# Starting the state-space scans of the text unit ahead of the retention mixer, with the mixer's pieces placed between the scans

### Which function is being tuned?

```python
# mixer over the image rows (1024 x 64), one batch element per core
q, k, v = x @ Wq + bq, x @ Wk + bk, x @ Wv + bv
y = ((d_gamma * (q @ k.T)) @ v) @ Wo + bo
h = where(y >= 0, y, prelu_a * y)
h = concatenate([h, txt])                       # 1536 x 64
h = h + fwd(layernorm(h)) + flip(bwd(flip(layernorm(h))))
# fwd, bwd: rmsnorm, in_proj, causal conv, silu, then for each of 128 channels x 16 states
#   delta = softplus(dt @ dt_w.T + dt_b);  s = exp(delta * A) * s + delta * B * xc;  y = sum(s * C) + xc * D
#   out = (y * silu(z)) @ out_proj.T + residual
h = h + ffn(layernorm(h))                       # router picks the upper half of the rows
```

### What was edited?

- The mixer's pieces 0 and 1 stay ahead of the scans; pieces 2 to 7 are placed at pairs 0 to 3, 6 and 7 of the text unit, with their scores in the two du banks.
- The weights come in one pack for each direction, backward first; the text rows come first in the other queue, in a layout with 1 KB runs.
- Copies that prepare weights move from ScalarE to VectorE. The bias of the mixer's output is added by a matmul of ones; ScalarE takes the two relu parts, and VectorE joins them in one operation.
- The norm coefficients are split in two groups: those of the rms rows, and later those of the residual.
- y_part gets memory of its own, and pairs 4 and 5 of the first unit write into parts of xc and sz.
- There is code for drives on GpSimd, but its list, DRIVES, is empty: all drives are on VectorE, as before.

```diff
+DRIVES = [(), (), (), (), (), ()]
+MIX_PAIRS = {0: 2, 1: 3, 2: 4, 3: 5, 6: 6, 7: 7}
+FRONT_MIXES = 2
...
             def score(p):
-                at_least(pe, sc_mixed, p - 1)
+                at_least(pe, sc_mixed, p)
+                if p < FRONT_MIXES:
+                    to = 2
+                else:
+                    to = DU_BANK
+                    J = next(k for k, q in MIX_PAIRS.items() if q == p)
+                    pe.wait_ge(drive_done, by_vector(min(J, 6) + 2))
...
             def spread_du(J, i):
+                if J - 2 in MIX_PAIRS and J - 2 <= max(MIX_PAIRS):
+                    pe.wait_ge(sc_mixed, MIX_PAIRS[J - 2] + 1)
...
+            def relus(hh):
+                act.wait_ge(y_mm, hh + 1)
+                at_least(act, prelu, hh)
+                y = RETAINED[hh][:, 0:TC * DM].rearrange("p (t d) -> p t d", t=TC)
+                a.activation(y_neg[:, :, :], y, ACT.Relu, scale=-1.0).then_inc(relu_done, 1)
+                a.activation(y, y, ACT.Relu).then_inc(relu_done, 1)
...
+            negative_a(1)
+            nc.scalar.preload_act_table_set("silu_and_others")
             rms_rows(2)
             queries(0)
-            queries(1)
+            normed(2)
+            silu_x(0)
+            softplus(0)
+            act.wait_ge(a_done, 1)
             values()
...
             for u in range(NU):
                 for j in range(PAIRS):
...
+                    if u == 1 and j == 0:
+                        retained(1)
+                        relus(1)
                     if pair(u, j) + 2 < NU * PAIRS:
                         decays(pair(u, j) + 2)
+                    if u == 0:
+                        if j == 0:
+                            queries(1)
+                        if j == 1:
+                            retained(0)
+                            relus(0)
+                        if j == 2:
+                            rms_rows(0)
+                        if j == 4:
+                            normed(0)
+                        if j == 5:
+                            session(1)
+                            softplus(1)
+                            b_copy(1)
...
             for J in range(END):
                 u, j = divmod(J, PAIRS)
+                if J < 6:
+                    if J in MIX_PAIRS:
+                        score(MIX_PAIRS[J])
+                    if j in (3, 4, 5):
+                        keep_clock(J + 2)
+                    for i in range(2):
+                        spread_delta(J + 2, i)
+                    for i in range(2):
+                        spread_du(J + 2, i)
+                    if J in MIX_PAIRS:
+                        retain(MIX_PAIRS[J])
...
+                if J == 7:
+                    c_rows(1)
+                    retain(7)
+                    conv_z(1)
+                    for i in range(2):
+                        spread_du(8, i)
+                    for i in range(2):
+                        spread_delta(9, i)
+                    skip(0)
+                    sums(0, 2)
...
             products(0)
             for J in range(END):
                 u, j = divmod(J, PAIRS)
-                if J + 1 < END:
+                if J + 1 < END and J > 7:
                     products(J + 1)
-                scans(J)
+                scan(J, 0)
+                if J < 7:
+                    products(J + 1)
+                scan(J, 1)
+                if J in MIX_PAIRS:
+                    mix(MIX_PAIRS[J])
+                if J == 7:
+                    products(8)
+                if u == 0:
+                    if j == 3:
+                        prelus(0)
+                        norm(0)
...
-                if J == 0:
+                if J == 8:
                     prelus(1)
                     norm(1)
```

More of the change, by code:

```diff
@@ L193, in build @@
         decay_done, drive_done = sem("decay_done"), sem("drive_done")
+        u_in = [sem(f"u_spread_in{k}") for k in range(2)]
+        pool_drive, du_stored = sem("pool_drive_done"), sem("du_stored")
         scanned, part_done, state_added = sem("scanned"), sem("c_product"), sem("state_added")
@@ L237, in needs, with by_vector, by_pool, wait_drives @@
             return max(chunk_ready(x) for x in (c, other) if 0 <= x < NC)
-        TURN_BANK = {2: 5, 0: 7, 1: 7}
+        def by_vector(J):
+            return sum(1 for k in range(J) if k not in POOL_DRIVES)
+        def by_pool(J):
+            return sum(1 for k in range(J) if k in POOL_DRIVES)
+        def wait_drives(eng, J):
+            at_least(eng, drive_done, by_vector(J))
+            at_least(eng, pool_drive, by_pool(J))
         COMPARE_ORDER = [*range(TC, NT), *range(TC)]
-        PRELU_OPS, COEF_OPS, COEF3_OPS = 3, 6, 5
+        COEF_OPS, COEF3_OPS = 4, 5
         DL_BANK, DU_BANK, Y_BANK, SIDE = 0, 4, bank[6], bank[7]
+        TURN = {2: bank[5], 0: Y_BANK, 1: SIDE}
+        RETAINED = [Y_BANK, SIDE]
+        Q_BANK = [bank[0], SIDE]
+        Z_BANK = [SIDE, Y_BANK] + [SIDE] * (NU - 2)
+        X_BANK = [bank[1], Y_BANK] + [SIDE] * (NU - 2)
+        RAW_BANK = [bank[5], Y_BANK] + [SIDE] * (NU - 2)
+        B_BANK = [SIDE, Y_BANK] + [SIDE] * (NU - 2)
+        C_BANK = [SIDE, Y_BANK] + [SIDE] * (NU - 2)
         LAST_OUT = bank[5]
@@ L336, in _ @@
-                    if j == 3 and u + 1 < NU:
-                        delta_x(u + 1)
+                        for J in range(2, 4):
+                            if J in POOL_DRIVES:
+                                pool_drive_pair(J)
+                    if pair(u, j) + 4 in POOL_DRIVES:
+                        pool_drive_pair(pair(u, j) + 4)
             coefficients3(1)
@@ L718, in _ @@
             pe.wait_ge(fills, 1)
-            for _ in range(3):
+            for _ in range(WARM):
                 mm(SIDE[:, :], y_gate[:, 0:P], y_gate[:, :])
@@ L722, in _, with keys, queries @@
             pe.wait_ge(fills, 2)
-            for i in range(2):
+            def keys(i):
                 mm(bank[2 + i][:, :], W["w_kk"], x_t[:, cols(i)]).then_inc(k_mm, 1)
-                mm(bank[i][:, :], W["w_qq"], x_t[:, cols(i)]).then_inc(q_mm, 1)
+            def queries(i):
+                at_least(pe, c_copied, i)
+                mm(Q_BANK[i][:, :], W["w_qq"], x_t[:, cols(i)]).then_inc(q_mm, 1)
+            prepare_delta()
+            keys(0)
+            queries(0)
+            pe.wait_ge(bw_in, 16)
+            turn(2)
+            keys(1)
+            pe.wait_ge(k_copied, 2)
+            pe.wait_ge(q_copied, 1)
+            conv_x(0)
+            score(0)
+            raw_delta(0)
             for s in range(NI):
@@ L802, in weight_columns, with sums @@
                 last.then_inc(wcol_mm, 1)
+            def sums(lo, up):
+                for k in range(lo, up):
+                    for i in range(2):
+                        add_state(k, i)
             END = NU * PAIRS
@@ L806, in _ @@
                 u, j = divmod(J, PAIRS)
+                if J < 6:
[3 more added lines that the diff above has]
+                        keep_clock(J + 2)
+                    for i in range(2):
+                        spread_delta(J + 2, i)
+                    for i in range(2):
+                        spread_du(J + 2, i)
+                    if J in MIX_PAIRS:
+                        retain(MIX_PAIRS[J])
+                    if j == 0:
+                        queries(1)
+                    if j == 2:
+                        mixer_out(0)
+                    if j == 4:
+                        turn(0)
+                        conv_x(1)
+                    continue
+                if J == 6:
+                    score(6)
+                    raw_delta(1)
+                    retain(6)
+                    score(7)
+                    b_rows(1)
+                    for i in range(2):
+                        spread_delta(8, i)
+                    continue
+                if J == 7:
+                    c_rows(1)
+                    retain(7)
+                    conv_z(1)
+                    for i in range(2):
+                        spread_du(8, i)
+                    for i in range(2):
+                        spread_delta(9, i)
+                    skip(0)
+                    sums(0, 2)
+                    for i in range(2):
+                        spread_du(9, i)
+                    sums(2, 4)
+                    for i in range(2):
+                        spread_du(10, i)
+                    mixer_out(1)
+                    sums(4, 6)
+                    continue
                 if J + 2 < END:
@@ L948, in norm @@
                 if c < TI // CH:
[L949 removed]
+                    dve.wait_ge(prelu, c + 1)
                 else:
@@ L969, in scans @@
                 way, end = (slice(None), CH - 1) if d == 0 else (slice(None, None, -1), 0)
-                for i in range(2):
-                    o = h[d][:, 2 * j + i, :]
-                    if before is not None:
-                        dve.wait_ge(scanned, 2 * pair(before, j) + i + 1)
```

(28 more changed lines are left out.)

565 lines of the change are left out of this document (308 added, 257 removed).

### What does the profiler show before the change?

How to read it: one execution, slowest core, us unless ns; L and a number is a source line. 1 busy time by engine, 2 the same in 40 slices (tenths; PEclk the granted TensorE clock), 3 DMA queues, 4 the chain that set the end, 5 groups by cost and what they waited for, 6 DMA issues and landing times. The chain is left out here.

```text
span 278.4 us, 3286 instructions; the slowest of 8 cores (270.7 to 278.4 us)
## 1 busy us (share of the span) xinstructions
PE 248.6 (89%) x1013; PEld 93.5 (34%) x1013; DVE 210.4 (76%) x285; ACT 149.0 (54%) x244; POOL 137.3 (49%) x98
## 2 busy tenths in 40 slices
PE   7699997988788999999999999999999998387791
PEld 3442232523223333433333334333323333033350
DVE  2251480388788998999999999999999999127483
ACT  1376204124974987569743894459433544235550
POOL 3301012049575758665866586666767767502001
PEclk9968998559959999999999999999999999859595
DMA  5993000000000000000000000000000000000002
GB/s 145 272 334 127 2 0 0 1 1 0 0 2 0 0 1 2 0 0 1 2 0 0 2 0 1 0 1 2 0 2 0 0 0 1 2 0 0 0 0 59
DMA packets 4840, 6.71 MB, mean 24 GB/s; under 512 B 2292, under 2 KB 2420, under 8 KB 4824
## 3 DMA queue, kind: packets, MB, share of 16 engines
q1 hardware_dynamic: 4000, 5.51, 6.7%
q10 hardware_dynamic: 824, 1.00, 1.2%
HBM read 6.11 MB, written 0.39 MB: 23 GB/s over the span
## 5 line engine op out<-in xcount | busy, mean ns | idle before, releaser
L451 ACT ACTIVATE psum<-psum,a_neg 128x512 f32<-128x512 f32 x96 | 60.3, 658 | 61.2 <-PE psum L573 59.8
L573 PE MATMUL psum<-delta,pick 32*128 32x512 f32 x192 | 78.6, 656 | 0.0
L320 POOL TENSOR_TENSOR front<-states,c_all 128x1024 f32<-128x1024 f32 x24 | 56.4, 2352 | 38.9 <-DVE states L977 22.6
L573 PE MATMUL psum<-du,pick 32*128 32x512 f32 x192 | 67.2, 664 | 4.2 <-DVE states L960 2.4
L320 POOL TENSOR_TENSOR front<-gamma,c_all 128x1024 f32<-128x1024 f32 x24 | 56.4, 2352 | 28.8 <-DVE gamma L977 28.8
L960 DVE TENSOR_TENSOR states<-psum,b_all 128x1024 f32<-128x1024 f32 x48 | 57.8, 1204 | 14.2 <-PE psum L573 12.7
L977 DVE TENSOR_TENSOR_SCAN states<-psum,states 128x512 f32<-128x512 f32 x48 | 57.8, 1246 | 2.6 <-ACT psum L451 2.6
L977 DVE TENSOR_TENSOR_SCAN gamma<-psum,gamma,states 128x512 f32<-128x512 f32 x32 | 39.2, 1265 | 0.5 <-ACT psum L451 0.5
L573 PEld LDWEIGHTS psum<-delta,pick 32*128 32x128 f32 x192 | 24.2, 188 | 33.5 <-issue 33.2
L573 PEld LDWEIGHTS psum<-du,pick 32*128 32x128 f32 x192 | 24.8, 192 | 19.4 <-issue 19.4
L573 PE MATMUL psum<-front,ssm_weights 128*32 128x512 f32 x192 | 27.5, 624 | 2.7 <-POOL front L320 2.7
(11 more groups left out here) (113 smaller groups left out, 254.4 us busy)
## 6 DMA issues: line engine op xcount, KB each, us to landing
gamma<-in_gamma_t SPq DMA_DIRECT2D x8, 512.0 KB, 14.4
ssm_weights<-in_pack_ssm ACTq DMA_DIRECT2D x1, 708.0 KB, 12.7
front<-in_first SPq DMA_DIRECT2D x1, 504.0 KB, 5.3
ffn_weights<-in_pack_ffn SPq DMA_DIRECT2D x1, 391.5 KB, 13.0
out<-x_rms SPq DMA_DIRECT2D x1, 256.0 KB, 2.7
mix_weights<-in_pack_mix ACTq DMA_DIRECT2D x1, 128.5 KB, 8.7
resid<-in_txt ACTq DMA_DIRECT2D x1, 128.0 KB, 7.4
out<-x_rms SPq DMA_DIRECT2D x1, 128.0 KB, 2.8
```

The lines of the kernel that those rows point to most:

```text
L320: g_.tensor_tensor(y_part[:, J % 4, :, :], h[d][:, 2 * j:2 * j + 2, :], c_all[:, u % 2, :].rearrange("p (o t) -> p o t", o=1).to_broadcast ...
L451: a.activation(o[:, :], o[:, :], ACT.Exp, scale=a_neg[:, n:n + 1]).then_inc(decay_done, 1)
L573: return t_.matmul(o, lhsT, rhs, start=start, stop=stop, **kw)
```

### How long did it take before?

| | before |
|---|---|
| time, median of 3 runs | 278.48 us (276.77 to 280.12) |
| time of the profiled execution | 280.29 us |
| its span, slowest core | 278.4 us |
| spans of the eight cores | 270.7 to 278.4 us |
| PE / DVE / ACT / POOL busy | 248.6 / 210.4 / 149.0 / 137.3 us |
| granted TensorE clock, slowest core | 0.902 |

### What was predicted before the run?

It took VectorE to bound the long middle, behind a front part where it mostly waits. The second unit starting near 71 instead of 90.5 us gains 19.5, less 5 is 14.5 us: 264 us, range 257 to 271 us.

### Faster or slower?

Slower: a run takes 2.9% more time than it did.

The kernel after the change takes 286.42 us (median of 5 runs, 285.74 to 286.89) against 280.12 us before on the same chip (276.77 to 281.89): ratio 1.0289, 95% interval 1.0205 to 1.0374. It is slower by 3%. All ratios here compare only executions in which neither die ran behind the other at a lower clock, so they differ from the quotient of the medians, which are taken over all executions.

The account below looks back on a forecast made before the run.

Parts of the forecast that it names:

- The first scan at about 24 us, 32 us earlier: Front part: softplus at 17 to 18 us without the mixing, then delta, two spreads and a product before the first scan.
- Four pairs at about 6 us: First unit: drive product, score, mixing product and du spread follow one another in two du banks, 6 us instead of 3.5.
- Two pairs at 4, two at 6 and 3 us for waiting, 47 us in all; the second unit begins near 71 us: Rest of the first unit, 3 us being normalising and ScalarE's queue; second unit near 71 us instead of 90.45.
- The second unit pays about 5 us: Second unit: about 5 us lost to the second half's prelu and norm, late state sums and GpSimd's backlog.
- From the third unit on nothing changes: Third unit onward and the end part: no change in time expected.
- The way I named for a slower kernel: First unit: low TensorE clock, bank chain at 8 us a pair, ScalarE's queue stopping decays; 64 us, about 281 us whole.

### Why was the prediction wrong?

The forecast was 264 us, 14.5 us faster; measured are 286.4 us, 3% slower (ratio 1.0289).

Some words first. The scans run in six units, one for each direction and third of the rows, and a unit has eight pairs of state tiles (0 to 7). For each pair TensorE spreads delta and du over the state rows, and VectorE multiplies du by B (the drive) and scans. The entry of a unit is the chain that prepares its inputs. A piece is an eighth of the mixer. A filler is a matmul of zeros that keeps TensorE busy.

**The main cause.** The change starts the scans early by putting six of the mixer's pieces between those of the first unit. For that it reorders everything else in the first two units, and that order costs more than the early start brings. The text unit's first scan comes 28.6 us earlier (core 1: 51.5 to 22.9 us), but from there to the third unit's first scan it takes 94.6 us instead of 64.0. It is not the pieces that fill this time: with all eight of them ahead of the scans, two fillers a pair and the same order of the rest, the two units took 94.0 us and the kernel 300.3 us (the clock, 0.67 between 75 and 95 us, is at most 5 us of that by an estimate from TensorE's busy time there). With the entries of the second and third unit (mixer's output, norm, turn, convolution, silu, softplus, B, C, gate) moved to early places (and one filler a pair instead of two, and the state sums one pair earlier), it took 283.5 us and the two units 76.2. With the spreads of delta and du in turn, du one pair further ahead and the drives ahead of both scans again, it took 279.4 us and the two units 68.1. That is the time before the change, within 1%. So, with the pieces first, the order of the entries costs 17 us and that of the spreads and drives 4 us; with the new order, placing the pieces between the scans saves 14 us (300.3 against 286.4). The ends of the last scans on the slowest cores say the same with 17, 5 and 17 us (258.4, 241.6, 236.7 and, in the changed kernel, 241.8 us); the 3 us between 14 and 17 lie in its end part, 42.9 against 39.4 us. The net of the two is the loss.

The kernel that has both, the pieces between the scans and the old order of the rest, was not measured. Whether the two effects add up there is not shown, and the one run that comes near it speaks against a simple sum: see the step that failed.

**"The first scan at about 24 us, 32 us earlier": right on the early cores, 4 us off on the late ones.** It came at 22.9 to 28.1 us on the eight cores, 28.1 on the slowest. Core 4, one of the late ones, got its inputs 2 us later than core 1 (7.5 against 5.7 us to landing); TensorE, idle 2.4 us for them instead of 0.5, then ran the first projections at 1.2 GHz (granted clock 0.50; 3.78 against 1.98 us).

**"Four pairs at about 6 us" with the drive, score, mixing product and spread in one chain through the du banks: right.** Pairs 0 to 4, the four with a piece and one without, took 30.0 us on core 1; my sum has 28. With the score matmuls of the moved pieces left out they took 24.7 us, so the chain, with these matmuls, costs 5.3 us.

**"Two pairs at 4, two at 6 and 3 us for waiting, 47 us in all; the second unit begins near 71 us": this step failed.** The terms for the first unit from pair 5 on were too small. The unit took 57.5 us and the second began at 80.5 us (core 1). On the slowest core these were 58.8 and 86.8 us: of the 16 us beyond the forecast 12 are the first unit and 4 the later first scan. From pair 5 to the second unit it took 27.6 us where my sum has 16 to 19, with 13.5 us of waits. I counted the second unit's entry as work on ScalarE beside the scans. It is a serial chain over TensorE, ScalarE and GpSimd, it can start only behind piece 3 and its prelu, and all its steps use one PSUM bank, so the state sums of the first unit wait as well and GpSimd stands 10.3 us. That this chain is the whole of the loss is not shown. With the pieces left between the scans, but the entry of the second unit made independent of the mixer and begun early, only one of the waits ended (4.9 to 1.1 us ahead of pair 7). The first unit took 54.2 us, the second grew to 39.9 us, and the time stayed at 286.4 us (ratio 1.0188, 1.0100 to 1.0275), with the last scan 2 us later on the slowest core. The spread that the second unit's first drive waits for stood in TensorE's queue behind the state sums (72.69 to 74.61 us) and the last piece, and the clock was down to 0.83 between 35 and 55 us and 0.66 between 75 and 95 us.

**"The second unit pays about 5 us": right in kind, short in size.** It took 37.0 us against 29.5, 7.5 more. With all pieces first, moving the entries of the second and third unit to early places took it from 38.2 to 31.6 us, so the late entry of the third unit is most of it.

**"From the third unit on nothing changes": nearly.** The third took 1.5 us more. The end part on the slowest core was 42.9 us against 42.0.

**What I read wrongly.** I took VectorE's idle time in the front part for room. TensorE was not idle there: between 15 and 120 us it was busy for 95.6 us before and 94.9 us after (core 1; 3.2 and 7.7 us of it fillers, at mean granted clocks of 0.89 and 0.95), while VectorE's busy time in the same stretch fell only from 75.7 to 74.6 us. The page "Perfetto Trace Analysis" of the Trainium skill, section "Optimization Strategy", says that stages bound by different engines may gain from being interleaved. The runs agree for the pieces alone (300.3 to 286.4 us); for the change as a whole they don't (3% slower).

**The way I named for a slower kernel** ended at 281 us, with a first unit of 64 us and the second at 88: TensorE stays at its lower clock, the banks' chain takes 8 us a pair, and ScalarE's queue stops the decays. The outcome was near (the second unit at 86.8 us on the slowest core), but by luck: the chain stayed at 6 us a pair, ScalarE ended only 0.8 of VectorE's 19.9 us of waits in the first unit (core 1), and the clock cost 3 us, as a core at a full clock between 55 and 75 us shows (first unit 54.9 us against 57.5). What stays open is how many of the 13.5 us could be had with the pieces left between the scans. All eight PSUM banks are in use there.

### What carries over to other kernels?

In this kernel an early start of the scans was worth only what the next hand-over let through. Before moving a stage, list the next unit's serial preparation step by step, with the banks it needs and its place in each in-order queue, and price that chain. When a stage is moved, add up the engine that is busy at both places (here TensorE, 95 of 105 us), not the one that waits. When an experiment takes matmuls out, read the granted clock of the stretch, and put fillers in if it fell: here that alone was 8 of 308.5 us. And compare the ends of stages before explaining a difference of 4 us in the total: here the part behind the last scan differed by as much from profile to profile.

### What did the runs show of the hardware that I had not expected?

- Taking the pieces' matmuls out from between the scans, all else in its new order, made each pair longer, 6.3 us instead of about 6: the granted clock fell to 0.50 (1.2 GHz) for the whole of 55 to 75 us. With two filler matmuls a pair it was 0.94 there, pairs 0 to 4 took 23.5 instead of about 31 us, and the kernel 8 us less (308.5 to 300.3).
- Spreads of 32 rows in turn (delta, du, delta, du) end eight passes in 1.14 us; delta first and then du take 2.1 us (1.98 us on core 1 from 47.11 us on, where the granted clock was 1.00, so it isn't the clock). "TensorE: Matmul & The Clock Gate" of the Trainium skill, section "The mechanism", says that matmuls in different row groups overlap, and the rows agree: by the kernel's code delta of one pair and du of the pair behind it lie in different strips of 32 rows, delta and du of one pair in the same.
- The end part, from the last scan to the end of the span, takes about 38.9 us on some cores and 42.8 us on others of the same run (before the change 38.8 on core 1, 42.5 on core 0). Core 1 before had 38.8 us at a clock of 0.84 between 235 and 270 us, core 1 after 42.8 us at 0.71. A core's total therefore says little about a change ahead of that part when the difference is that small; the stage marks do. What decides between the two clocks there stays open.
